# Cross-attention layers: four heads at a time with separate denominators, in place of two heads with a ones block

## The diff under test

Attention takes four heads at a time (16 quads). The values' left operand has 32 columns for each head and no ones; the four heads write four groups of 32 partitions of one accumulator. For the denominators GpSimd adds the exponentials of two neighbouring key tiles (all four heads in one instruction; where the second tile is narrower, it copies the part before), and TensorE multiplies that sum by a 128x32 matrix of ones, once for each head, into a second accumulator; this trails by three tiles. ScalarE copies both accumulators out, each half of 512 queries by itself. The maxima are taken for four heads by half of the queries. The loops are unrolled. The mask is scanned by VectorE as 32-bit words instead of by GpSimd, and the second layer's mask is converted by the transfer rather than by GpSimd.

```diff
-RING = 4
+RING = 3
-PROBS = 8
+QUAD = 4
+QUADS = B * H // QUAD
+PLACES = 4
+LAG = 3
...
+    group = [[(h, hf * (KB // 2) + t, (hf * (KB // 2) + t + 1) * P if causal else S) for t in range(KB // 2) for h in range(QUAD)]
+             for hf in range(NCH)]
+    NU = QUAD * KB // 2
...
-        vs = m.sb("vs", [P, 2, KB, 2, 2 * DH])
-        probs = m.sb("probs", [P, PROBS, CH])
+        vs = m.sb("vs", [P, 2, KB, QUAD * DH])
+        probs = m.sb("probs", [P, PLACES, QUAD, CH])
+        pairs = m.sb("pairs", [P, 2, QUAD, CH])
...
-        acc = m.ps("acc", [P, NCH, CH])
+        acc = m.ps("acc", [P, CH])
+        total = m.ps("total", [P, CH])
...
+            for x in range(NPAIR):
+                (_, _, _, w0), (_, _, _, w1) = heads_of_pair[x]
+                at = w0 - w1
+                pool.wait_ge(exps, 4 * (2 * x + 2))
+                if x >= 2:
+                    pool.wait_ge(summed, x - 1)
+                a, c = 2 * x % PLACES, (2 * x + 1) % PLACES
+                if at:
+                    nc.gpsimd.tensor_copy(pairs[:, x % 2, :, 0:at], probs[:, a, :, 0:at]).then_inc(paired, 1)
+                nc.gpsimd.tensor_tensor(pairs[:, x % 2, :, at:w0], probs[:, a, :, at:w0], probs[:, c, :, 0:w1], ALU.add
+                                        ).then_inc(paired, 1)
...
+                for h in range(QUAD):
+                    if h == 0 and g >= PLACES:
+                        act.wait_ge(used, g - PLACES + 1)
+                        act.wait_ge(paired, added[(g - PLACES) // 2 + 1])
...
-                for h in range(2):
-                    last = nc.tensor.matmul(acc[2 * DH * h:2 * DH * (h + 1), hf, at:at + w], vs[:, r % 2, j, h, :],
-                                            probs[:, (2 * p + h) % PROBS, 0:w], start=j == 0, stop=True,
-                                            skip_group_check=True)
+                for h in range(QUAD):
+                    last = nc.tensor.matmul(acc[DH * h:DH * (h + 1), at:at + w], vs[:, n % 2, j, h * DH:(h + 1) * DH],
+                                            probs[:, g % PLACES, h, 0:w], start=j == 0, stop=True, skip_group_check=True)
                 last.then_inc(used, 1)
...
+            def sum_up(x):
+                n, p = divmod(2 * x, NP)
+                hf, j, q0, w = steps[p]
...
+                pe.wait_ge(paired, added[x + 1])
+                at = q0 - hf * CH
+                for h in range(QUAD):
+                    last = nc.tensor.matmul(total[DH * h:DH * (h + 1), at:at + w], ones[:, :], pairs[:, x % 2, h, 0:w],
+                                            start=j == 0, stop=True, skip_group_check=True)
+                last.then_inc(summed, 1)
...
+                for g in range(NG):
+                    for h in range(2):
+                        if g + 1 < NG:
+                            by_key(g + 1, h, masked)
+                    values(g)
+                    if g >= LAG and (g - LAG) % 2 == 0:
+                        sum_up((g - LAG) // 2)
+                    for h in range(2, QUAD):
+                        if g + 1 < NG:
+                            by_key(g + 1, h, masked)
+                    for e, s in stream[asked:asked_by[g]]:
+                        by_query(e, s, masked)
+                    asked = asked_by[g]
```

More of the change, by code:

```diff
@@ L453, in _, with ahead @@
                             last.then_inc(rows_turned, 1)
-RING = 4
+RING = 3
 SBANKS, TBANKS = 2, 2
-PROBS = 8
+QUAD = 4
+QUADS = B * H // QUAD
+PLACES = 4
+LAG = 3
 def attend(nc, tag, q, k, v, att, sums, mask=None, scan=None):
     causal = mask is None
-    SPB = RING if causal else 2 * PAIRS
-    TURNS = NSTEP // SPB
     ROWS = 3 * DH
     SCAN = 4
[L482 to L494, removed]
+    LOADS = 9 * 16
+    steps = [(hf, j, q0, (hf + 1) * CH - q0) for hf in range(NCH) for j in range(KB)
+             for q0 in [max(hf * CH, j * P) if causal else hf * CH] if q0 < (hf + 1) * CH]
+    NP = len(steps)
+    NG = QUADS * NP
+    NPAIR = NG // 2
+    first_of_half = [min(p for p, x in enumerate(steps) if x[0] == hf) for hf in range(NCH)]
+    last_of_half = [max(p for p, x in enumerate(steps) if x[0] == hf) for hf in range(NCH)]
+    assert all((last_of_half[hf] - first_of_half[hf]) % 2 == 1 for hf in range(NCH))
+    group = [[(h, hf * (KB // 2) + t, (hf * (KB // 2) + t + 1) * P if causal else S) for t in range(KB // 2) for h in range(QUAD)]
+             for hf in range(NCH)]
+    NU = QUAD * KB // 2
+    GROUPS = NCH * QUADS
+    stream = []
+    for e in range(GROUPS):
+        for s in range(NU):
+            stream.append((e, s))
+            if s == 0 and e:
+                stream.append((e - 1, "turn"))
+    stream.append((GROUPS - 1, "turn"))
+    def ahead():
+        due = [(e // NCH) * NP + first_of_half[e % NCH] - 3 for e in range(GROUPS)]
+        need = [stream.index((e, "turn")) + 1 for e in range(GROUPS)]
+        done, out = need[0], []
+        for g in range(NG):
+            pace = max((-(-(n - done) // (d - g + 1)) for n, d in zip(need, due) if d >= g and n > done), default=0)
+            done = min(done + pace, len(stream))
+            out.append(done)
+        return need[0], out
+    START, asked_by = ahead()
+    heads_of_pair = [(steps[2 * x % NP], steps[2 * x % NP + 1]) for x in range(NPAIR)]
+    added = [0]
+    for (_, _, _, w0), (_, _, _, w1) in heads_of_pair:
+        added.append(added[-1] + (2 if w0 > w1 else 1))
@@ L505, in attend @@
+        vs = m.sb("vs", [P, 2, KB, QUAD * DH])
+        probs = m.sb("probs", [P, PLACES, QUAD, CH])
+        pairs = m.sb("pairs", [P, 2, QUAD, CH])
+        att_sb = m.sb("att_sb", [P, 2, CH])
+        sum_sb = m.sb("sum_sb", [P, 2, CH])
+        row_max = m.sb("row_max", [P, 2, NU])
+        neg_max = m.sb("neg_max", [NU, P], F32R)
+        ones = m.sb("ones", [P, DH])
         ident = m.sb("ident", [P, P])
[L506 removed]
         if causal:
+            identb = m.sb("identb", [P, P], BF16)
@@ L543, in attend @@
         used = m.sem("used")
-        att_out = m.sems("att_out", NCH)
+        paired = m.sem("paired")
+        summed = m.sem("summed")
+        acc_out = m.sem("acc_out")
+        total_out = m.sem("total_out")
         att_stored = m.sems("att_stored", 2)
+        sum_stored = m.sems("sum_stored", 2)
         block = m.block()
[L548 to L557, removed]
@@ new lines, in load_qk @@
+            def load_qk(n):
+                rows = slice(n * QUAD * DH, (n + 1) * QUAD * DH)
+                for j, part in enumerate((0, 1, 0)):
+                    for hf in range(NCH):
+                        sp.dma_start(qs[j * DH:(j + 1) * DH, n % RING, hf, :, :].bitcast(FP32),
+                                     q[part][rows, hf * CH:(hf + 1) * CH].rearrange("(h d) n -> d h n", h=QUAD)
+                                     ).then_inc(qk_loaded[n % RING], 16)
+                for j, part in enumerate((0, 0, 1)):
+                    sp.dma_start(ks[j * DH:(j + 1) * DH, n % RING, :, :].bitcast(FP32),
+                                 k[part][rows, :].rearrange("(h d) n -> d h n", h=QUAD)).then_inc(qk_loaded[n % RING], 16)
@@ L593, in _ @@
+            load_qk(0)
+            load_v(0)
             if not causal:
                 sp.dma_start(found[:, :], mask[1].rearrange("p a -> a p")).then_inc(found_loaded, 16)
[L595 to L620, removed]
+            load_qk(1)
+            put_maxima(0)
+            for n in range(QUADS):
+                if n:
+                    sp.wait_ge(used, n * NP)
+                if n + 2 < QUADS:
+                    load_qk(n + 2)
+                if n + 1 < QUADS:
+                    load_v(n + 1)
+                if scan is not None and n < SCAN:
+                    if n >= SCAN // 2:
+                        sp.wait_ge(scanned, n - SCAN // 2 + 1)
+                    sp.dma_start(piece[:, n % (SCAN // 2), :].rearrange("p (t n) -> p t n", t=B * KB // SCAN),
+                                 scan[0][n * B * KB // SCAN:(n + 1) * B * KB // SCAN, :, :].bitcast(U32).rearrange("t p n -> p t n")
+                                 ).then_inc(scan_loaded[n % (SCAN // 2)], 16)
+                put_maxima(2 * n + 1)
+                if n:
+                    store_att(2 * n - 1)
+                    store_sums(2 * n - 1)
+                store_att(2 * n)
+                store_sums(2 * n)
+                if n + 1 < QUADS:
+                    put_maxima(2 * n + 2)
@@ L656, in _ @@
-            if not causal:
-                def addends(b, place):
-                    pool.wait_ge(mask_loaded, b * 16 + 16)
-                    pool.nop(nofuse=True)
-                    nc.gpsimd.tensor_scalar(addend[:, place, :, :], bits[:, :, :], -BIG, None, ALU.mult
-                                            ).then_inc(mask_ready, 1)
-                addends(0, 0)
-                with pool.Fori(0, TURNS) as i:
-                    for place in range(SPB // PAIRS):
-                        b = i * (SPB // PAIRS) + place
```

(164 more changed lines are left out.)

195 lines of the change are left out of this document (78 added, 117 removed).

## The program it belongs to

```python
# layer 0: q = x, k = v = ctx
Q, K, V = q @ Wq.T + bq, k @ Wk.T + bk, k @ Wv.T + bv             # split into 16 heads of 32
sim = softmax(where(causal, Q_ @ K_.T / sqrt(32), -1e9))
att_h = layer_norm(sim @ V_ + q)
x = gelu(att_h @ W1.T + b1) @ W2.T + b2 + att_h
# layer 1: query = x, key = value = ctx
q, k, v = rope(query @ q_w + q_b), rope(key @ k_w), value @ v_w + v_b
attn = softmax(where(attn_mask, -inf, q @ k.T * SCALE))            # 16 heads of 32
x = (attn @ v) @ proj_w + proj_b + query
```

## Baseline

| what | value |
|---|---|
| time, median of 3 runs | 3697.58 us (3684.2 to 3698.41) |
| profiled execution: its own time | not listed apart from the 3 runs |
| profiled execution: span of the profile | 3691.9 us |
| busy, share of the span: TensorE matmul (PE) | 90% |
| VectorE (DVE) | 52% |
| ScalarE (ACT) | 36% |
| GpSimd (POOL) | 19% |
| mean granted TensorE clock | 0.948 |

### Its profile

One profiled execution on the slowest core, in us unless ns is written; L12 is line 12 of the kernel. 1 busy time (PEld: TensorE's weight loads), 2 busy tenths in 40 slices (PEclk: granted clock), 3 DMA queues, 4 the chain that ended last, 5 costly groups with the idle time before them and its releaser, 6 DMA issues. The chain is left out here.

```text
span 3691.9 us, 48670 instructions
## 1 busy us (share of the span) xinstructions
PE 3323.3 (90%) x14548; PEld 1999.8 (54%) x14548; DVE 1934.7 (52%) x2241; ACT 1343.7 (36%) x2360; POOL 717.0 (19%) x350
## 2 busy tenths in 40 slices
PE   5999979999999927999999967299999999999957
PEld 4888854444444416878887856144444434444436
DVE  6556545545555555444444438465555555555543
ACT  1222214444444412222222222135555555555521
POOL 3313346100000011122222235330020020020025
PEclk8999979999999968999999988679999999999979
DMA  6566564444444332111111125622232232232259
GB/s 206 178 208 208 178 154 111 88 88 92 92 92 87 84 112 74 46 47 46 47 46 46 46 85 180 181 56 59 57 81 63 54 82 58 58 81 61 55 162 290
DMA packets 360733, 372.82 MB, mean 101 GB/s; under 512 B 225121, under 2 KB 264578, under 8 KB 360578
## 3 DMA queue, kind: packets, MB, share of 16 engines
q1 hardware_dynamic: 339522, 297.92, 31.8%
q0 software_dynamic: 21056, 72.92, 6.5%
HBM read 251.72 MB, written 118.49 MB: 100 GB/s over the span
## 5 line engine op out<-in xcount | busy, mean ns | idle before, releaser
L712 DVE TENSOR_REDUCE att_row_max<-att_s_bank 128x1 f32<-128x1024 f32 (+7 forms) x1072 | 1048.8, 990 | 859.1 <-PE att_s_bank L758 474.4
L692 ACT ACTIVATE att_probs<-att_t_bank 128x512 f32<-128x512 f32 (+3 forms) x1792 | 891.4, 549 | 974.9 <-PE att_t_bank L774 612.5
L793 PE MATMUL att_acc<-att_probs,att_vs 128*64 128x512 f32 (+3 forms) x3584 | 888.5, 574 | 0.0
L758 PE MATMUL att_s_bank<-att_ks,att_qs 96*128 96x512 f32 x1876 | 669.1, 442 | 83.9 <-issue 58.4
L758 PEld LDWEIGHTS att_s_bank<-att_ks,att_qs 96*128 96x128 f32 x1876 | 305.4, 196 | 699.8 <-issue 590.1
L774 PE MATMUL att_t_bank<-att_qs,att_ks 97*128 97x512 f32 (+3 forms) x1796 | 592.7, 405 | 0.0
L774 PEld LDWEIGHTS att_t_bank<-att_qs,att_ks 97*128 97x128 f32 x1796 | 337.4, 196 | 47.7 <-ACT att_probs L692 0.8
L793 PEld LDWEIGHTS att_acc<-att_probs,att_vs 128*64 128x64 f32 x3584 | 177.7, 135 | 252.1 <-issue 235.1
L1122 DVE CAST ffn_g_hi<-ffn_gelu 128x512 fp32r<-128x512 f32 x128 | 85.1, 665 | 356.0 <-ACT ffn_gelu L1035 355.6
L661 POOL TENSOR_SCALAR att_addend<-att_bits 128x8192 bf16<-128x8192 uint8 x5 | 104.5, 20903 | 821.0 <-DMA att_bits<-in_mask 821.0
L1035 ACT ACTIVATE ffn_gelu<-ffn_hid,ffn_b 128x512 f32<-128x512 f32 x128 | 88.0, 688 | 420.4 <-PE ffn_hid L1155 420.3
(11 more groups left out here) (141 smaller groups left out, 3906.0 us busy)
## 6 DMA issues: line engine op xcount, KB each, us to landing
att_qs<-scratch_q0h SPq DMA_DIRECT2D x70, 256.0 KB, 4.5
att_ks<-scratch_k0h SPq DMA_DIRECT2D x70, 256.0 KB, 6.0
att_qs<-scratch_q1h SPq DMA_DIRECT2D x70, 256.0 KB, 4.3
att_ks<-scratch_k1h SPq DMA_DIRECT2D x70, 256.0 KB, 6.0
att_vs<-scratch_v SPq DMA_DIRECT2D x132, 128.0 KB, 6.8
scratch_v<-proj_full SPq DMA_DIRECT2D x64, 256.0 KB
scratch_att<-att_att_sb SPq DMA_DIRECT2D x128, 128.0 KB
q_raw<-scratch_x POOLq DMA_DIRECT2D x10, 1024.0 KB, 9.8
```

What stands on the lines that cost most here:

```text
L692: nc.scalar.activation(probs[:, u % PROBS, 0:w], t_bank[:, u % TBANKS, 0:w], ACT.Exp, scale=SCALE).then_inc(exps, 1)
L712: nc.vector.tensor_reduce(row_max[:, r % 2, h * KB + t:h * KB + t + 1], s_bank[:, s % SBANKS, 0:w], AX.X, ALU.max).then_inc(s_free[s % SBA ...
L758: last = nc.tensor.matmul(to[:, k0:k1], qs[0:ROWS, r % RING, h, t * P:(t + 1) * P], ks[0:ROWS, r % RING, h, k0:k1], start=True, stop=True)
L793: last = nc.tensor.matmul(acc[2 * DH * h:2 * DH * (h + 1), hf, at:at + w], vs[:, r % 2, j, h, :], probs[:, (2 * p + h) % PROBS, 0:w], star ...
```

## A guess before measuring

The prediction took TensorE's work alone to bound the kernel. Savings of 95 us in the second layer and 78 in the first, with 10 us of run-in perhaps taken back, made about 170 us: 3530 us, range 3430 to 3650.

## Timing with the edit

The edit cost 1.5% of the run time.

The changed kernel took 3745.4 us (median of 4, 3740.3 to 3757.7) where the kernel before took 3694.7 us. The ratio is 1.015, with a 95% interval from 1.0127 to 1.0174: slower by 51 us. The profiled execution of the changed kernel spans 3745.5 us, at a mean granted TensorE clock of 0.917 (before: 0.948).

A forecast was written before the change was run, and what follows sets the result against it.

The forecast's parts named there:

- Only TensorE's work is on the path: Second layer's attention: TensorE busy for all 400 us of a stretch, VectorE and ScalarE little over half, GpSimd a twentieth.
- the larger first load: Loads at the start: may take back the 10 us that the shorter run-in of the maxima may save.
- The column tiles: Values' product in attention: four tiles of 32 columns share the array, so four heads take about 1.1 us, not 2.02.
- The rival: Values and ones products: only two column tiles run at once, ending about 4120 us; slower by over 0.5% had chance 0.17.
- The ones product (for the denominators): Attention: the ones matmul costs as much as the values for every second tile, 0.55 us each.
- The second layer: Its attention: 2.02 us becomes 1.65 for four heads, over 256 tiles 95 us saved.
- the sum: Savings of both layers' attention, with the run-in and first load: together about 170 us.
- The first layer: Its attention: values' 335 us halve to 168, the ones product adds about 90, 78 us saved.
- GpSimd: Attention: its addition of 128x2048, about 4.7 us, stays off the path, under the 7.7 us of two tiles of four heads.

## Afterwards

### Why the prediction was wrong

The forecast was 3530 us with a range of 3430 to 3650; the measured time is 3745.4, slower where a gain was forecast.

**The main cause.** Each group of row maxima is negated and written as an 8 KB row into the queries' buffer, on the same queue as the loads of four further heads. The change doubled those loads to 3.5 MB and left the row of a quad's second half behind them and behind the wait for the quad before; and by halving the queries it moved the need for that row to four narrow tiles later. In the first layer TensorE then stood still 81.5 us for the buffer that such a row still held and 45.6 us for the row itself, and after a stop it could fall to the lower of its two clock levels (a granted clock of 0.50 for about 6 us after a stop of 6 us; 0.89 in the mean over the first layer's attention instead of 1.00). With that one transfer issued ahead of that wait and of the loads, and nothing else altered, the kernel took 3577.6 us, 168 us less, and 3.1% less than the kernel before. How the 168 us divide between the wait and the loads is open.

**The step that failed** is "Only TensorE's work is on the path." It was read from a stretch of the second layer, where all four heads' tiles are wide, and applied to both layers. In the first layer of the changed kernel TensorE was without work for 195 of 935 us: the chain from the maxima through their transfer to the scores was on the path. A row without idle time says what bounds the kernel before; it does not say how much room the other chains have. In the first layer causality leaves only four key tiles, 512 to 128 queries wide, in the first half of a quad. In one quad of the trace their values' products began at 1017.2, 1021.0, 1025.0 and 1034.9 us, the last one behind the stop: 9 us after the first, TensorE had already come to the next turn of the maxima, and VectorE got its buffer only at 1031.8. The prediction priced the loads of the new quad only at the start of the stage ("the larger first load"), and left them out between the quads.

**The column tiles: right.** The forecast was about 1.1 us for four heads; the trace shows eight records in 1.06 us, and the values' product went from 888.5 to 451.2 us. The rival, that only two of four tiles run at once, is thereby ruled out. Going from two to four tiles gave 888.5/451.2 = 1.97 here. The Trainium skill (TensorE: Matmul & The Clock Gate, "Measured speedup vs the span model") gives 2.38 times for three column tiles; no run here has three, so that figure itself is not tested.

**The ones product (for the denominators): right.** Half of the new values' time was forecast, and it measured 232.2 us against 451.2.

**The second layer: right in direction, the gain too small.** 95 us were forecast, 118 measured, and 134 with the row sent first (1236.3 to 1102.5 us). The term that was mis-sized is the step, one key tile of four heads: it took 3.10 us without and 3.95 with the ones product, 3.53 in the mean, against 4.30 before, where the sum had only 0.37 saved. The scores by query now run as four records in a row, 1.07 us, where before two records stood alone at 0.74 us each time, and the ones product adds 0.85 us, not 1.1. At 0.77 us saved for each of 256 tiles the layer should have gained about 198 us; some 80 of them were taken back, most of it by two terms that the sum had at nothing. TensorE was idle for 51 of 960 us in the middle of the layer (2 of 1090 before), mostly waiting for reductions and negated maxima, and its first score began 73.0 us after the projection instead of 56.8.

**The first layer: wrong.** 78 us of gain were forecast and 158 us of loss measured. Of the swing, 147 us are the row's (995.8 to 849.2 us with the row first): the waits for the row and its buffer fell by 109 us, and an estimate for the rest is about 40 us of faster matmuls, since in the middle of the stage 4836 instructions kept TensorE busy for 740.2 us with the row late, and 4680 for 677.4 us with it in time. Most of what is left of the swing is a second wait that the prediction did not have either: the scores by query, from which VectorE takes the maxima, come in bursts of three and more units through two banks. With the row first and the bursts split in two, TensorE's waits for the reductions fell from 55.4 to 7.0 us and the stage to 790.5 us, 47 less than before the change. With the row first and reductions over the first 128 keys only (the rest of the maxima left out; one run) it took 774.7, 63 less, of the 78 forecast.

**GpSimd: right.** An addition of 128x2048 was put at 4.7 us and took 4.57 in the mean; the ones product waited 3.3 us in all for it. The two tiles that it has to hide behind were put at 7.7 us (the prediction's own terms give 7.9) and took 7.05.

**Luck.** That 3577.6 us with the row first lies near the forecast of 3530 does not bear the sum out: the second layer then gained 134 us where 95 were forecast, and the first lost 12 where 78 of gain were.

### What to carry to other kernels

When a change makes the unit of work larger, look for the small transfer that shares a queue with its loads: its delay grows with the load, and where the step around it shrinks, it comes onto the path. Issue the transfer that closes a loop of dependences ahead of bulk loads that are needed only later, and ahead of the wait that those loads stand behind. A stop of some microseconds on TensorE should be priced at more than its length (here the clock was at its lower level for about 6 us after 6 us without a matmul), and a bound read in one stage should be read again in each stage of another shape.

### What was not expected of the hardware

- In the first layer a transfer of 8 KB landed in 1.8 us with no loads before it and in up to 14.8 us behind 3.5 MB on its queue; its issue held the queue for 5.28 us where it otherwise took 0.5. The hold goes with the place: with the row sent first, the store that then stood next behind the loads held the queue for 4.72 us instead of 0.36.
- After 6 us without a matmul the granted clock was 0.50 (1.2 of 2.4 GHz) for the next 6 us, and the ones product of four heads took 1.93 us instead of 1.04.
- Four 32-column tiles ran side by side with no loss against two of 64 columns: eight records in 1.06 us, against four in 1.08.
